# Reordering the preparation of a one-core macaron transformer block

### Which function is being tuned?

```python
def ffn(x):                       # x: tokens x 128
    scores = sigmoid(x @ gate.T)  # 8 experts in 2 groups of 4
    sel = top2(keep_best_group(scores + corr_bias))
    top = scores[sel] / scores[sel].sum(-1)
    lat = x @ fc1_w.T             # 128 -> 64
    routed = sum(top[e] * (relu(lat @ w1[e].T) ** 2 @ w2[e].T) for e in sel) @ fc2_w.T
    shared = relu(x @ up_w.T) ** 2 @ down_w.T   # 128 -> 512 -> 128
    return routed + shared

def attn(x):
    q, k, v = split_heads(x @ qkv_w.T)
    q, k = rotary(q), rotary(k)
    w = softmax(q @ k.T * 8 ** -0.5 + min(kpos - qpos, 0) * slopes * 8.0)
    return join_heads(w @ v) @ proj_w.T + proj_b

x = x + 0.5 * ffn(layernorm(x))
x = x + attn(layernorm(x))
x = x + 0.5 * ffn(layernorm(x))
```

### What was edited?

Chunk 0's statistics and moments go to the front of VectorE's list; small operations on the slopes, the gate's low part, the normalised tiles and the low parts of the weights follow in a new order. ScalarE instead of VectorE copies w1_t and fc2_t out of PSUM, and copies w_out's routed half before xn_t. TensorE makes the folded input weights (FOLD_IN) before the rotated ones (ROT), and at the end of the preparation runs ten overwritten products of 384 columns (WARM_PREPARED), which wait for a first count of w_ready. In the second block TensorE awaits the zeros of the coefficient tile only at the first product that reads that tile, and GpSimd writes these zeros before half_power. Four overwritten products of 512 columns are added at step 33, in a slot of scores that is free there; the fill of the first key rows moves from step 0 to 38 and the first diagonal table from step 2 to 39.

```diff
@@ -255,7 +255,7 @@
             turned_in, high_in, down_turned = sem("turned_in"), sem("high_in"), sem("down_turned")
             slopes = io["L0_attn_slopes"].rearrange("(a h) -> a h", a=1)
             known = IN_COL + SHARED
-            UP, QKV, GATE, ROT, FOLD_IN, FOLD_OUT = range(1, 7)
+            UP, QKV, GATE, FOLD_IN, ROT, FOLD_OUT = range(1, 7)
 
             fold_loads = [
                 (ident[:, :], consts["ident"]),
@@ -319,21 +319,24 @@
                 for dst, src in loads:
                     act.dma_start(dst, src).then_inc(c_loaded, 16)
                 act.dma_start(pos, consts["pos"].broadcast_to([P, SEQ])).then_inc(pos_loaded, 16)
+                act.wait_ge(fold_turned, 1)
+                copy(w1_t[:, :], bank[1][0:LATENT, :])
+                copy(fc2_t[:, :], bank[5][0:LATENT, 0:P]).then_inc(fold_copied, 1)
                 act.wait_ge(turned_in, UP)
                 copy(w_hi[:, IN_COL:known], bank[0][:, :]).then_inc(high_in, 1)
                 act.wait_ge(turned_in, QKV)
                 copy(w_hi[:, QKV_COL:ROT_COL], bank[4][:, 0:3 * DIM]).then_inc(high_in, 1)
                 act.wait_ge(turned_in, GATE)
                 copy(w_gate[:, 0:EXPERTS], bank[3][:, 0:EXPERTS]).then_inc(high_in, 1)
+                act.wait_ge(turned_in, FOLD_IN)
+                copy(w_hi[:, known:W_COLS], bank[5][:, :]).then_inc(high_in, 1)
                 act.wait_ge(turned_in, ROT)
                 copy(proj_t[:, :], bank[7][:, 2 * P:3 * P])
                 copy(w_hi[:, ROT_COL:IN_COL], bank[7][:, 0:2 * DIM]).then_inc(high_in, 1)
-                act.wait_ge(turned_in, FOLD_IN)
-                copy(w_hi[:, known:W_COLS], bank[5][:, :]).then_inc(high_in, 1)
+                act.wait_ge(turned_in, FOLD_OUT)
+                copy(w_out[:, ST:HT, :], bank[6][:, :].rearrange("p (t n) -> p t n", n=DIM))
                 act.wait_ge(turned, 1)
                 copy(xn_t[:, 0, :], bank[1][:, :]).then_inc(xt_high, 1)
-                act.wait_ge(turned_in, FOLD_OUT)
-                copy(w_out[:, ST:HT, :], bank[6][:, :].rearrange("p (t n) -> p t n", n=DIM))
                 act.wait_ge(down_turned, 1)
                 copy(w_out[:, 0:ST, :], bank[2][:, :].rearrange("p (t n) -> p t n", n=DIM))
                 act.wait_ge(t_loaded, 16 * len(table_loads))
@@ -354,13 +357,13 @@
                     last = tr(bank[4][:, i * P:(i + 1) * P], raw_qkv[:, i, :], ident[:, :])
                 last.then_inc(turned_in, 1)
                 tr(bank[3][:, 0:EXPERTS], raw_gate[:, :], ident[0:EXPERTS, 0:EXPERTS]).then_inc(turned_in, 1)
+                pe.wait_ge(fold_copied, 1)
+                nc.tensor.matmul(bank[5][:, :], raw_fc1[:, :], w1_t[:, :], start=True, stop=True).then_inc(turned_in, 1)
                 pe.wait_ge(c_loaded, 16 * len(loads))
                 for i in range(2):
                     nc.tensor.matmul(bank[7][:, i * P:(i + 1) * P], raw_qkv[:, i, :], turn[:, :], start=True, stop=True)
                 last = tr(bank[7][:, 2 * P:3 * P], raw_proj[:, :], ident[:, :])
                 last.then_inc(turned_in, 1)
-                pe.wait_ge(fold_copied, 1)
-                nc.tensor.matmul(bank[5][:, :], raw_fc1[:, :], w1_t[:, :], start=True, stop=True).then_inc(turned_in, 1)
                 for t in range(4):
                     last = nc.tensor.matmul(bank[6][:, t * P:(t + 1) * P],
                                             raw_w2[:, 2 * t:2 * t + 2, :].rearrange("l e i -> l (e i)"),
@@ -373,56 +376,57 @@
                 for t in range(4):
                     last = tr(bank[2][:, t * P:(t + 1) * P], raw_down[:, t * P:(t + 1) * P], ident[:, :])
                 last.then_inc(down_turned, 1)
+                pe.wait_ge(w_ready, 1)
+                for _ in range(WARM_PREPARED):
+                    nc.tensor.matmul(bank[3][:, P:CHUNK], w_hi[:, 0:P], w_hi[:, 0:3 * P], start=True, stop=True)
 
             @block.vector
             def _(dve):
                 v = nc.vector
+                dve.wait_ge(ln_loaded[0], 16)
+                statistics(nc, stats, x_ln[:, 0], 0, norm_step)
+                moments(nc, dve, norm_tiles, 0, norm_step, 0)
                 dve.wait_ge(slope_loaded, 16 * len(slope_loads))
                 v.tensor_scalar(slope16[:, :], slope16[:, :], 8.0, None, ALU.mult).then_inc(prep_v, 1)
-                dve.wait_ge(prep_v, 1)
+                v.tensor_scalar(allowed[:, :], slope_head[:, :], reach[:, 0:1], reach[:, 1:2], ALU.mult, ALU.add).then_inc(prep_v, 1)
+                dve.wait_ge(prep_v, 2)
                 for j in range(GH):
                     rows = slice(BLOCK * j, BLOCK * (j + 1))
                     last = v.tensor_copy(slope[rows, :], slope16[rows, j:HEADS:GH])
                 last.then_inc(prep_v, 1)
-                dve.wait_ge(prep_v, 2)
+                v.tensor_scalar(allowed[:, :], allowed[:, :], SHIFT_LIMIT, None, ALU.min).then_inc(allowed_set, 1)
+                dve.wait_ge(prep_v, 3)
                 v.tensor_copy(slope_hi[:, :], slope[:, :]).then_inc(prep_v, 1)
-                dve.wait_ge(prep_v, 3)
-                v.tensor_tensor(slope_lo[:, :], slope[:, :], slope_hi[:, :], ALU.subtract)
-                v.tensor_scalar(k_add[:, :], slope_hi[:, :], row_sel[:, 0:1], row_sel[:, 2:3], ALU.mult, ALU.add)
-                v.tensor_scalar(q_add[:, :], slope_hi[:, :], row_sel[:, 4:5], None, ALU.mult).then_inc(prep_v, 1)
-                dve.wait_ge(prep_v, 4)
-                v.scalar_tensor_tensor(out=k_add1[:, :], in0=slope_lo[:, :], scalar=row_sel[:, 1:2],
-                                       in1=k_add[:, :], op0=ALU.mult, op1=ALU.add)
-                v.scalar_tensor_tensor(out=q_add1[:, :], in0=slope_lo[:, :], scalar=row_sel[:, 5:6],
-                                       in1=q_add[:, :], op0=ALU.mult, op1=ALU.add).then_inc(rows_set, 1)
-                dve.wait_ge(fold_turned, 1)
-                v.tensor_copy(w1_t[:, :], bank[1][0:LATENT, :])
-                v.tensor_copy(fc2_t[:, :], bank[5][0:LATENT, 0:P]).then_inc(fold_copied, 1)
-                dve.wait_ge(ln_loaded[0], 16)
-                statistics(nc, stats, x_ln[:, 0], 0, norm_step)
-                moments(nc, dve, norm_tiles, 0, norm_step, 0)
-                v.tensor_scalar(allowed[:, :], slope_head[:, :], reach[:, 0:1], reach[:, 1:2], ALU.mult, ALU.add).then_inc(prep_v, 1)
-                dve.wait_ge(prep_v, 5)
-                v.tensor_scalar(allowed[:, :], allowed[:, :], SHIFT_LIMIT, None, ALU.min).then_inc(allowed_set, 1)
-                dve.wait_ge(high_in, UP)
-                v.tensor_tensor(w_lo[:, IN_COL:known], bank[0][:, :], w_hi[:, IN_COL:known], ALU.subtract)
-                dve.wait_ge(high_in, QKV)
-                v.tensor_tensor(w_lo[:, QKV_COL:ROT_COL], bank[4][:, 0:3 * DIM], w_hi[:, QKV_COL:ROT_COL], ALU.subtract)
+                dve.wait_ge(high_in, GATE)
+                v.tensor_tensor(w_gate[:, EXPERTS:2 * EXPERTS], bank[3][:, 0:EXPERTS], w_gate[:, 0:EXPERTS],
+                                ALU.subtract).then_inc(w_ready, 1)
                 dve.wait_ge(rstd_ready[0], 1)
                 for t in range(TILES):
                     last = v.tensor_scalar(xn[:, t, :], x_ln[:, 0, t, :], mean[:, 0, t:t + 1], rstd[:, 0, t:t + 1],
                                            ALU.subtract, ALU.mult)
                 last.then_inc(norm_ready, 1)
-                dve.wait_ge(high_in, GATE)
-                v.tensor_tensor(w_gate[:, EXPERTS:2 * EXPERTS], bank[3][:, 0:EXPERTS], w_gate[:, 0:EXPERTS], ALU.subtract)
+                dve.wait_ge(prep_v, 4)
+                v.tensor_tensor(slope_lo[:, :], slope[:, :], slope_hi[:, :], ALU.subtract)
+                v.tensor_scalar(k_add[:, :], slope_hi[:, :], row_sel[:, 0:1], row_sel[:, 2:3], ALU.mult, ALU.add)
+                v.tensor_scalar(q_add[:, :], slope_hi[:, :], row_sel[:, 4:5], None, ALU.mult).then_inc(prep_v, 1)
+                dve.wait_ge(high_in, UP)
+                v.tensor_tensor(w_lo[:, IN_COL:known], bank[0][:, :], w_hi[:, IN_COL:known], ALU.subtract)
+                dve.wait_ge(high_in, QKV)
+                v.tensor_tensor(w_lo[:, QKV_COL:ROT_COL], bank[4][:, 0:3 * DIM], w_hi[:, QKV_COL:ROT_COL], ALU.subtract)
+                dve.wait_ge(xt_high, 1)
+                v.tensor_tensor(xn_t[:, 1, :], bank[1][:, :], xn_t[:, 0, :], ALU.subtract).then_inc(xt_ready, 1)
+                dve.wait_ge(prep_v, 5)
+                v.scalar_tensor_tensor(out=k_add1[:, :], in0=slope_lo[:, :], scalar=row_sel[:, 1:2],
+                                       in1=k_add[:, :], op0=ALU.mult, op1=ALU.add)
+                v.scalar_tensor_tensor(out=q_add1[:, :], in0=slope_lo[:, :], scalar=row_sel[:, 5:6],
+                                       in1=q_add[:, :], op0=ALU.mult, op1=ALU.add).then_inc(rows_set, 1)
+                dve.wait_ge(high_in, FOLD_IN)
+                v.tensor_tensor(w_lo[:, known:W_COLS], bank[5][:, :], w_hi[:, known:W_COLS], ALU.subtract)
                 dve.wait_ge(high_in, ROT)
```

(25 more changed lines are left out.)

### Where does the old version spend its time?

One profiled execution on the slowest core, in us unless ns is written; L12 is line 12 of the kernel. 1 busy time (PEld: TensorE's weight loads), 2 busy tenths in 40 slices (PEclk: granted clock), 3 DMA queues, 4 the chain that ended last, 5 costly groups with the idle time before them and its releaser, 6 DMA issues.

```text
span 743.0 us, 14147 instructions
## 1 busy us (share of the span) xinstructions
PE 693.1 (93%) x5399; PEld 372.2 (50%) x5399; DVE 438.9 (59%) x1164; ACT 541.6 (73%) x469; POOL 203.5 (27%) x174
## 2 busy tenths in 40 slices
PE   3998899998999999999999999999997999998986
PEld 2786444454444444465545445464453444542575
DVE  4568745738757658558587583565464435435544
ACT  3677778768777788778786887787877878777514
POOL 1114423332333332332323233232221221220320
PEclk9799999999999999999999999999999899999999
DMA  8012522121362500206114102031422000010100
GB/s 264 1 30 71 183 73 63 27 88 41 106 150 70 149 20 19 90 8 150 37 31 123 32 5 87 20 98 48 105 51 63 1 5 19 13 48 19 38 16 19
DMA packets 41006, 46.07 MB, mean 62 GB/s; under 512 B 9187, under 2 KB 27211, under 8 KB 40803
## 3 DMA queue, kind: packets, MB, share of 16 engines
q1 hardware_dynamic: 39058, 43.70, 21.6%
q10 hardware_dynamic: 1872, 1.39, 0.6%
HBM read 25.48 MB, written 19.32 MB: 60 GB/s over the span
## 4 chain that ended last, share of the span: by engine, by line
PE 69%; ACT 16%; DVE 5%; issue 5%; POOL 2%; POOLq 0%; DVEq 0%; ACTq 0%
PE f_acc L1114 20%; ACT weights L1492 14%; PE f_bank_o L1257 14%; PE f_scores L1093 13%; PE f_bank_h L1064 11%; PE f_bank_c L1235 2%; PE f_acc L1257 1%; PE f_scores L1064 1%; PE f_bank_h L1292 1%; DVE f_xn L1594 1%; ACT weights L1486 1%; PE f_bank_c L1199 1%; PE f_bank_c L1210 1%; PE f_bank_h L1158 1%; PE f_bank_c L1201 1%
## 5 line engine op out<-in xcount | busy, mean ns | idle before, releaser
L1492 ACT ACTIVATE weights<-f_scores 128x2048 f32<-128x2048 f32 (+6 forms) x220 | 400.2, 1819 | 116.7 <-PE f_scores L1093 114.1
L1114 PE MATMUL f_acc<-weights,v_res 128*9 128x512 f32 (+7 forms) x1920 | 233.5, 563 | 0.5 <-DVE f_o_out L1886 0.3
L1257 PEld LDWEIGHTS f_bank_o<-w_out,f_hid 128*128 128x128 f32 x928 | 120.3, 192 | 74.3 <-issue 63.9
L1257 PE MATMUL f_bank_o<-w_out,f_hid 128*128 128x128 f32 x928 | 137.2, 286 | 2.1 <-ACT f_hid L1413 0.9
L1093 PE MATMUL f_scores<-q_op,k_full 25*128 25x512 f32 (+10 forms) x1344 | 116.7, 390 | 18.9 <-ACT weights L1492 13.8
L1895 DVE TENSOR_TENSOR weights<-weights,ediag 128x512 f32<-128x512 f32 x128 | 91.4, 715 | 57.8 <-ACT weights L1492 57.6
L1531 POOL TENSOR_TENSOR f_hid<-f_hid,f_relu 128x512 f32<-128x512 f32 x52 | 75.0, 1443 | 143.8 <-DVE f_hid L1758 142.8
L1093 PEld LDWEIGHTS f_scores<-q_op,k_full 25*128 25x128 f32 (+1 forms) x1344 | 56.3, 183 | 82.0 <-ACT weights L1492 53.8
L1531 POOL TENSOR_TENSOR f_hid<-f_relu 128x512 f32<-128x512 f32 x52 | 58.9, 1134 | 129.3 <-ACT f_relu L1407 129.3
L1064 PE MATMUL f_bank_h<-xn_t,w_hi 128*128 128x512 f32 x224 | 82.2, 448 | 0.8 <-ACT f_relu L1407 0.8
L1758 DVE TENSOR_TENSOR f_hid<-f_relu,f_bank_c 128x512 f32<-128x512 f32 x54 | 37.0, 684 | 66.1 <-PE f_bank_c L1235 35.6
(11 more groups left out here) (251 smaller groups left out, 737.1 us busy)
## 6 DMA issues: line engine op xcount, KB each, us to landing
q_parts<-f_parts SPq DMA_DIRECT2D x18, 256.0 KB
k_parts<-f_parts SPq DMA_DIRECT2D x18, 256.0 KB
q_op<-q_parts SPq DMA_DIRECT2D x48, 96.0 KB
k_full<-k_parts SPq DMA_DIRECT2D x48, 96.0 KB
o_scratch<-f_o_out SPq DMA_DIRECT2D x124, 18.0 KB
x_ln<-in_L_attn_x_dram SPq DMA_DIRECT2D x8, 256.0 KB, 3.1
rope<-const_rope SPq DMA_DIRECT2D x1, 2048.0 KB, 10.6
x_scratch<-f_res SPq DMA_DIRECT2D x8, 256.0 KB, 2.4
```

What stands on the lines that cost most here:

```text
L1114: last = nc.tensor.matmul(acc[BLOCK * j:BLOCK * j + VW, 0:cols], v_res[:, c // HALVES, kt, col:col + VW], weights[:, n % WEIGHTS, j, at:at ...
L1257: last = nc.tensor.matmul(made[:, t * P:(t + 1) * P], hid[:, m, t * P:(t + 1) * P], w_out[:, m, :], start=(m == 0 and t == (2 * side if jo ...
L1492: nc.scalar.activation(weights[:, n % WEIGHTS, :, cols], scores[:, :, cols], ACT.Exp).then_inc(exps_done, 1)
```

### What were the times without the change?

| | before |
|---|---|
| time, median of 3 runs (range) | 745.44 us (745.08 to 746.02) |
| the profiled execution: time, span | 744.93 us, 743.0 us |
| busy, share of the span: PE, ACT, DVE, POOL | 93%, 73%, 59%, 27% |
| x_ln of chunk 0: load issued, median time to landing | 3.5 us, 4.8 us |
| chunk 0's statistics on VectorE begin | 11.29 us |
| the two blocks join | 18.44 us |
| first matmul of the second block | 19.22 us |

### Did it help?

About level: a run takes 0.41% less time than it did.

| | before | after |
|---|---|---|
| time, median (range, executions) | 745.56 us (743.24 to 748.01, 22) | 742.62 us (739.52 to 746.19, 22) |
| ratio after to before, 95% interval | | 0.9959 (0.9948 to 0.9970) |
| the profiled execution: time, span | 744.93, 743.0 us | 744.84, 743.0 us |
| first write of GpSimd behind the joint | 18.56 us | 19.85 us |
| first matmul of chunk 0's gate | 19.22 us | 20.04 us |

The change takes 2.9 us off the median. The executions of one kernel differ by some microseconds, and the profiled one of after is among its slower ones: its head is 2.60 us ahead of before's, and it loses that again at 80 us, in one stretch of half clock. So the traces are read here for what happens in the head, and the medians for what it is worth.

What follows compares the result with a forecast made beforehand. The start was taken to bound the kernel, in turn by preparation and TensorE. Gains of 0.7, 1.5, 1.9 and 1.0 make 5.1 us; 0.6 is given back, 4.5 stay: 741.0 us, within 738.9 and 743.4.

Steps and rivals of the forecast that it cites:

- The awaited memset goes, 0.7 us: Behind the joint: the first matmuls no longer wait for the coefficient tile's memset, saving 0.7 us with its queue.
- The norm starts 2.8 us earlier, and the joint comes 1.5 earlier: Preparation: chunk 0's norm starts some 2.8 us earlier; with ScalarE's added copies and VectorE's subtractions the joint gains 1.5 us.
- The ten products bridge the gap to the joint and spare 1.9 us at half clock: End of preparation: if the products bridge TensorE's gap, the 3.8 us of work at half clock shrink by 1.9.
- The four products at step 33 spare 1.0 us: Ahead of chunk 1's turn: they fill about a microsecond's gap and spare 1.0 us, half the slow stretch at 35 to 37.
- 0.6 us is given back by ScalarE and the moved fill: Behind step 37: ScalarE's rectify and square chain and the fill moved onto it cost an estimated 0.6 us.
- counter-case: Ten products at lower clock hold the joint to about 19 us, gap unbridged, moved fill delays routing: 746.5 us; slower 0.06.
- the rest only shifts along: Behind the head: TensorE and its feeders shift along with little lost, since all depends on data; 4.5 us stay.

### Why was the prediction right about the gain and wrong about two of its sources?

The forecast was 741.0 us, within 738.9 and 743.4, and faster with a chance of 0.86. The measured 742.62 us lies inside; the gain is 2.94 us (745.56 less 742.62) where 4.5 were forecast. That it lies inside is in part luck: of the four gains summed, one had the wrong sign in the traced execution, and another came about without the products it was ascribed to.

The main cause: the ten overwritten products at the end of the preparation keep TensorE at work up to the joint, behind which it runs at full clock, and the new order lets them run there almost for free. In the changed kernel they began at half clock, and the clock rose while they ran, at 18.20 us. From the begin of chunk 0's gate to that of chunk 1's 10.8 to 11.0 us pass in the five traces with the products and 12.8 to 13.7 in the five without; with the ten alone taken out of the changed kernel it was 13.71. In the median their share is not separated: without them the kernel took 0.9976 of before's time (0.9954 to 0.9998), which overlaps the whole change. With the old order and all the rest of the change the products end 1.85 us behind every other engine and delay the joint by that, and the kernel took 0.9986 of before's time (0.9968 to 1.0004). The new order alone took 1.0002 (0.9987 to 1.0016), so the gain is not the order's by itself. Both together, with the rest of the change, took 0.9959 (0.9948 to 0.9970), and the products ended only 0.37 us behind VectorE. The late wait for the zeros, the moved fill and the moved table were not taken out by themselves.

In the two traced executions the lead of 2.60 us at the attention's first exponential adds up from three parts: the gate begins 0.82 us later, 2.00 us are won from there to chunk 1's gate, and 1.42 us behind it, where the clock fell at 34.3 us before and did not after.

Step by step:

- "The awaited memset goes, 0.7 us": right, but a third less. From GpSimd's first write behind the joint to the gate 0.66 us passed before and 0.19 after; it was 0.66 in every trace in which TensorE awaits the zeros at the joint, and 0.19 to 0.22 in every one in which it does not.
- "The norm starts 2.8 us earlier, and the joint comes 1.5 earlier": this step failed. The statistics did begin at 8.41 instead of 11.29 us, but in the traced execution the joint came 1.29 us later (18.56 to 19.85 by GpSimd's first write). I had counted ScalarE and VectorE and not TensorE's own list. That list ran from 7.20 to 19.60 us without a gap, at the lower clock up to 18.20, and turned chunk 0 at 15.47, as before at 15.52, although the tiles were ready at 12.5. With 18 products ahead of the weights to bring the clock up, the same kernel turned chunk 0 at 13.37, began the gate at 17.96 and took 740.30 us (0.9934 of before's time, 0.9911 to 0.9956). So the new order removes VectorE's limit and leaves TensorE's; what it is worth depends on when the clock comes up. The prediction's counter-case was half right: the ten products did begin at the lower clock and held the joint past 19 us, but the clock rose all the same. Which share of the executions of the changed kernel have the clock up early was not measured; that its fastest (739.52 us) are of that kind is only argued.
- "The ten products bridge the gap to the joint and spare 1.9 us at half clock": right in size. The gate went from 1.70 to 0.89 us and the stretch up to the fifth hidden tile from 5.21 to 4.03, together 1.99 us. With the ten products alone taken out both went back, to 1.70 and 6.13 us.
- "The four products at step 33 spare 1.0 us": the stretch from chunk 1's gate to that chunk's last hidden tile did become 1.44 us shorter (18.59 to 17.15), because the clock stayed up. But with the four alone taken out it stayed up as well (16.99 us for the same stretch), and so it did in both traces of the new order alone, which lack the four too. The size was near, and the cause was not the four products. Why the clock fell at 34.3 us before is not settled.
- "0.6 us is given back by ScalarE and the moved fill": not seen. ScalarE's piece of a hidden tile that began at 41.14 us before begins at 38.51, and the attention's first exponential at 73.10 instead of 75.70: a lead of 2.6 us is carried without loss over 35 us.
- That the rest only shifts along held up to the attention's first exponential and not behind it. In the profiled execution one stretch at half clock, 79.6 to 86.5 us, took 2.84 us back, and the execution has the same span as before, 743.0 us. The new order without the ten products, without the four and by itself has such a stretch in its trace too, and the four traced kernels with the old order have none, so it can be a cost of the change. How many executions have it was not measured, and so no trace shows how the 2.94 us of the median come about behind the head.

The Trainium skill, page "TensorE: Matmul & The Clock Gate", section "What's actually happening", says that "the default state is throttled, and activity releases the throttle", and that the same kernel can show quite different numbers of slow matmuls from run to run. The traces agree with both: the first matmuls of every preparation without the 18 products ran at half speed (four transposes in 1.06 us, against 0.60 to 0.63 with them), and the new order was at full clock by its fold at 10.2 us in one execution, where the whole change, with the same lists up to there, had it at half (2.07 us instead of 1.12). How soon the release comes differs: at 10.43 us before, and after the change only at 18.20, 11 us into work without a gap.

### What carries over to other kernels?

Before you price a wait that goes away, list every engine that works up to the same joint, TensorE at the clock that its durations show there; the next limit may be only tenths of a microsecond behind. Overwritten products that bring the clock up belong into a gap that exists: where they end behind the other engines they hold the joint (by 1.85 us here under the old order) and give much of their gain back. Two parts of a change may show no clear gain each and one together, so test them apart and together, and judge effects of half a per cent by the median of many executions and by marks inside the traces, not by one span.

### What did the runs show of the hardware?

TensorE worked without a gap from 7.20 us on in the traced execution of the changed kernel and was still at half speed at 17 us (four transposes in 1.06 us), ten microseconds later. In the kernel before it was at full clock from 10.43 us, three microseconds after its first matmul. A wait of 2.23 us for one matrix, soon after the 18 products had brought the clock up, was followed by half speed again (from 11.54 us, the fold in 2.07). What decides when the clock rises is open. I had taken the clock in the preparation as given; in the six traces with the new order the gate begins at 17.28 to 20.66 us, at 17.28 to 17.96 in the three where the clock came up ahead of the fold.
